# Loading inside the first normalisation, a shared clearing of the value buffer, and an earlier exponential table in the causal stage

## The diff under test

The load block goes away: its transfers are issued at the head of the normalisation's block, each chunk of x with a semaphore of its own, for which the statistics of that chunk wait; TensorE waits for the identity matrices. VectorE clears the first 11 of the 22 tiles of the local value buffer `v` ahead of the statistics, GpSimd the other 11 and then `mt`. GpSimd adds the output bias to x in 16 pieces, after the scores' maxima of item `NG` (the fifth) were read for their first head group. In the causal stage ScalarE does one exponential on a single column at its start, and copies the high part of chunk 1 after the second of its copies for chunk 2, instead of after the last one for chunk 3.

```diff
-def load_stage(nc, M, args):
...
+class Start:
+    def __init__(self, nc, M, ctx, args):
+        self.nc, self.M, self.args = nc, M, args
+        self.x_in = [ctx.enter_context(nc.semaphore(f"ld_x_in{c}")) for c in range(NC)]
+        self.ident_in = ctx.enter_context(nc.semaphore("ld_ident_in"))
+
+    def load(self, sp):
...
+        for c in range(NC):
+            sp.dma_start(M.X[:, c * TPC:(c + 1) * TPC, :], x_v[:, c * TPC:(c + 1) * TPC, :]).then_inc(self.x_in[c], 16)
+        sp.dma_start(M.identF[:, :], args["identF"]).then_inc(self.ident_in, 16)
...
-            sp.wait_ge(loaded, 16 * (NC + 3))
...
     for t in range(NT):
+        if start and t % TPC == 0:
+            link.eng.wait_ge(start.x_in[t // TPC], 16)
         last = nc.vector.bn_stats(stats[:, t, :], src[:, t, :])
...
         @block.sync
         def _(sp):
+            if start:
+                start.load(sp)
             for to, what in loads:
...
         @block.vector
         def _(dve):
+            link = Chain(dve, wiped)
+            for to, value in wipe:
+                link(nc.vector.memset(to, value))
             vector(dve)
...
         @block.tensor
         def _(pe):
+            if start:
+                pe.wait_ge(start.ident_in, 48)
...
-             clear=((mt[:, :, :, :, :], 0.0), (v[:, :, :, :], 0.0), (v[:, :, :, HD:HD + 1], 1.0)))
+             clear=((v[:, NLT // 2:, :, :], 0.0), (v[:, NLT // 2:, :, HD:HD + 1], 1.0), (mt[:, :, :, :, :], 0.0)),
+             wipe=((v[:, 0:NLT // 2, :, :], 0.0), (v[:, 0:NLT // 2, :, HD:HD + 1], 1.0)))
...
                 pool.wait_ge(w_in, 16 * len(loads))
-                nc.gpsimd.tensor_tensor(M.X[:, :, :], M.X[:, :, :], bo[:, :].unsqueeze(1).broadcast_to([P, NT, C]),
-                                        ALU.add).then_inc(biased, 1)
+                pool.wait_ge(read, AT["top", NG, 0] + 1)
+                for t in range(NT):
+                    last = nc.gpsimd.tensor_tensor(M.X[:, t, :], M.X[:, t, :], bo[:, :], ALU.add)
+                last.then_inc(biased, 1)
...
             @block.scalar
             def _(act):
+                act.wait_ge(w_in, 16 * len(loads))
+                nc.scalar.activation(o[:, 0, 0:1], sixteen[:, 0:1], ACT.Exp)
                 high_act(act, 0)
...
                         raw_act(act, c, m)
                         u = upto
-                high_act(act, 1)
+                        if c == 2 and m == 1:
+                            high_act(act, 1)
```

More of the change, by code:

```diff
@@ L51, in spread, with moments @@
     return ap.unsqueeze(2).broadcast_to([ap.shape[0], ap.shape[1], n])
-def load_stage(nc, M, args):
-    with ExitStack() as ctx:
-        loaded = ctx.enter_context(nc.semaphore("ld_loaded"))
-        block = ctx.enter_context(nc.Block())
-        x_v = args["x"].rearrange("o (t p) c -> p (o t) c", p=P)
[L61 to L67, removed]
-            sp.wait_ge(loaded, 16 * (NC + 3))
-def moments(nc, link, src, stats, t1, t2, mean, var):
+class Start:
[4 more added lines that the diff above has]
+    def load(self, sp):
+        M, args = self.M, self.args
+        x_v = args["x"].rearrange("o (t p) c -> p (o t) c", p=P)
+        for c in range(NC):
+            sp.dma_start(M.X[:, c * TPC:(c + 1) * TPC, :], x_v[:, c * TPC:(c + 1) * TPC, :]).then_inc(self.x_in[c], 16)
+        sp.dma_start(M.identF[:, :], args["identF"]).then_inc(self.ident_in, 16)
+        sp.dma_start(M.identH[:, :], args["identH"]).then_inc(self.ident_in, 16)
+        sp.dma_start(M.ln[:, :], args["ln"]).then_inc(self.ident_in, 16)
+def moments(nc, link, src, stats, t1, t2, mean, var, start=None):
     for t in range(NT):
+        if start and t % TPC == 0:
+            link.eng.wait_ge(start.x_in[t // TPC], 16)
         last = nc.vector.bn_stats(stats[:, t, :], src[:, t, :])
@@ L84, in moments, with norm_rows @@
     return nc.vector.tensor_scalar(var[:, :], var[:, :], LN_EPS, None, ALU.add)
-def norm_rows(nc, M, ctx, name, src, dst, subtract_mean):
+def norm_rows(nc, M, ctx, name, src, dst, subtract_mean, start=None):
     def sb(n, shape, dt=F32):
@@ L101, in vector @@
         link = Chain(dve, step)
-        last = moments(nc, link, src, stats, t1, t2, mean, var)
+        last = moments(nc, link, src, stats, t1, t2, mean, var, start)
         if subtract_mean:
@@ L207, in norm_stage @@
 def norm_stage(nc, M, name, src, dst, dstT, subtract_mean=True, weight=None, loads=(), loaded=None,
-               clear=()):
+               clear=(), wipe=(), start=None):
     with ExitStack() as ctx:
-        vector, scalar, done = norm_rows(nc, M, ctx, name, src, dst, subtract_mean)
+        vector, scalar, done = norm_rows(nc, M, ctx, name, src, dst, subtract_mean, start)
+        wiped = ctx.enter_context(nc.semaphore(name + "wiped"))
         turned = ctx.enter_context(nc.semaphore(name + "turned"))
@@ L2157, in build @@
         M.ps = ctx.enter_context(nc.psum_tensor("ps", [P, 8, CH], F32))
-        load_stage(nc, M, args)
+        start = Start(nc, M, ctx, args)
         if stages >= 1:
-            local_attention(nc, M, args, partial(norm_stage, nc, M, "n0_", M.X, M.xn, M.xT))
+            local_attention(nc, M, args, partial(norm_stage, nc, M, "n0_", M.X, M.xn, M.xT, start=start))
         if stages >= 2:
```

## The program it belongs to

```python
x = x + _L0_attn_ref(_layernorm(x), w_qkv, b_qkv, w_proj, b_proj)      # 16 heads of 8, windows of 32 queries, 64 keys
x = x + _L0_ffn_ref(_layernorm(x), w_gate, w_up, w_down)               # blockwise FP4 quantised, silu(gate) * up
x = x + _L1_attn_ref(_layernorm(x), w_qkv, w_out, b_out, logit_scale)  # cosine attention, 16 heads of 64
x = x + _L1_ffn_ref(_layernorm(x), ln1_w, ..., Wd)                     # causal attention (16 heads of 8, 4 for keys), then 8 experts
```

## The kernel as it stood

| what | value |
|---|---|
| median of 3 runs | 2074.27 us (2072.07 to 2074.87) |
| the profiled execution | 2067.28 us, span 2065.5 us |
| busy: TensorE / VectorE / ScalarE / GpSimd | 1827.9 / 1637.8 / 1186.5 / 348.8 us |
| mean granted TensorE clock | 0.943 of full speed |
| x, four transfers of 256 KB | 3.6 us from issue to landing (median) |
| last operation of the first variance | begins at 18.64 us, takes 0.49 us |
| scaling of the 16 tiles in the first normalisation | begins at 20.54 us, takes 4.19 us |
| GpSimd adds the output bias to x (2048 columns) | begins at 26.90 us, takes 4.50 us |
| first matmul of the local attention | 27.21 us |
| first matmul of the causal stage | 1430.48 us |
| first exponential of the causal stage | 1460.40 us |

### Profiler output for the unedited kernel

How to read it: one execution, slowest core, us unless ns; L and a number is a source line. 1 busy time by engine, 2 the same in 40 slices (tenths; PEclk the granted TensorE clock), 3 DMA queues, 4 the chain that set the end, 5 groups by cost and what they waited for, 6 DMA issues and landing times. The chain is left out here.

```text
span 2065.5 us, 33104 instructions
## 1 busy us (share of the span) xinstructions
PE 1827.9 (88%) x12722; PEld 731.9 (35%) x12722; DVE 1637.8 (79%) x2652; ACT 1186.5 (57%) x1621; POOL 348.8 (17%) x210
## 2 busy tenths in 40 slices
PE   5995555899999999999999999996988999996998
PEld 2663442333333333333333333223322222333665
DVE  6666976898888888888888888786798999874666
ACT  2331216776676676767767677552466677774222
POOL 3000003321322213222133131001500000001110
PEclk9996677999999999999999999998799999998999
DMA  1000000000000000000000000002000000000001
GB/s 54 3 2 12 0 18 25 1 1 1 1 1 1 1 1 1 1 1 1 1 1 1 1 1 1 1 1 70 1 1 1 1 1 2 1 2 2 16 24 29
DMA packets 11149, 14.68 MB, mean 7 GB/s; under 512 B 2160, under 2 KB 9072, under 8 KB 10480
## 3 DMA queue, kind: packets, MB, share of 16 engines
q1 hardware_dynamic: 10992, 12.56, 1.9%
HBM read 11.50 MB, written 1.05 MB: 6 GB/s over the span
## 5 line engine op out<-in xcount | busy, mean ns | idle before, releaser
L1242 DVE TENSOR_TENSOR ca_acc<-ca_acc,ca_prob 128x1024 f32<-128x1024 f32 x480 | 651.3, 1357 | 84.5 <-ACT ca_prob L1195 54.7
L1195 ACT ACTIVATE ca_prob<-ps,ca_shift 128x1024 f32<-128x1024 f32 x512 | 542.0, 1110 | 152.1 <-PE ps L1136 152.1
L1146 PE MATMUL ps<-ca_prob,ca_v 128*64 128x512 f32 x2048 | 496.3, 605 | 0.0
L1784 ACT ACTIVATE gq_prob<-ps 128x1024 f32<-128x1024 f32 (+3 forms) x320 | 273.2, 896 | 116.4 <-PE ps L1755 63.9
L1128 PE MATMUL ps<-ca_qhh,ca_kT 128*128 128x512 f16 x1024 | 270.7, 383 | 20.4 <-ACT ca_prob L1195 15.2
L1688 DVE TENSOR_REDUCE gq_part<-ps 128x1 f32<-128x512 f32 x384 | 240.9, 683 | 24.5 <-PE ps L1631 23.5
L1146 PEld LDWEIGHTS ps<-ca_prob,ca_v 128*64 128x64 f32 x2048 | 124.5, 136 | 256.5 <-issue 255.4
L1631 PE MATMUL ps<-gq_k,gq_qall 64*128 64x512 f16 (+3 forms) x640 | 192.1, 365 | 25.4 <-DVE gq_part L1688 14.4
L1082 POOL TENSOR_TENSOR ca_rnorm<-ca_norm,ca_minus_half 128x16 f32<-128x16 f32 x32 | 115.2, 3601 | 521.5 <-DVE ca_norm L1054 521.5
L1136 PE MATMUL ps<-ca_qlo,ca_kT 64*128 64x512 f16 x1024 | 156.3, 384 | 0.0
L1775 PE MATMUL ps<-gq_prob,gq_v 128*32 128x512 f32 (+3 forms) x1280 | 154.2, 555 | 0.5 <-ACT gq_o L1790 0.5
(11 more groups left out here) (274 smaller groups left out, 2329.8 us busy)
## 6 DMA issues: line engine op xcount, KB each, us to landing
ex_wgu<-in_mx_wgu SPq DMA_DIRECT2D x8, 256.0 KB, 2.7
ca_w<-in_ca_w SPq DMA_DIRECT2D x1, 1536.0 KB, 6.0
la_masks<-in_la_masks SPq DMA_DIRECT2D x1, 1040.0 KB, 5.2
x<-in_x SPq DMA_DIRECT2D x4, 256.0 KB, 3.6
gq_cos<-in_gq_cos SPq DMA_DIRECT2D x1, 1024.0 KB, 5.8
gq_sin<-in_gq_sin SPq DMA_DIRECT2D x1, 1024.0 KB, 7.0
ex_wd<-in_mx_wd SPq DMA_DIRECT2D x8, 128.0 KB, 2.7
out<-x SPq DMA_DIRECT2D x4, 256.0 KB, 2.5
```

The lines of the kernel that those rows point to most:

```text
L1146: last = nc.tensor.matmul(psO[c % 2][j * DH:(j + 1) * DH, :], v[n % 2][:, kt, j * DH:(j + 1) * DH], prob[:, G % HELD, j, :], start=(kt == ...
L1195: nc.scalar.activation(prob[:, G % HELD, :, :], psS[G % 2], ACT.Exp, bias=shift[:, 0:1], scale=1.0 / (K_UP * Q_UP)).then_inc(probs, 1)
L1242: nc.vector.tensor_tensor(a, a, prob[:, G % HELD, :, :], ALU.add).then_inc(added, 1)
L1784: nc.scalar.activation(prob[:, S % HELD, :, a:CH], psS[S % 2][:, :, a:CH], ACT.Exp, scale=SC).then_inc(probs, 1)
```

## Expected

The prediction took two start-up stretches, each paced by one chain of waits, as what the change acts on; 8 + 3 - 0.3 gave about 11 us less, so 2063.5 us, range 2057 to 2069.

## Measured

The kernel needs nearly the same time, 0.38% less.

The changed kernel took 2067.56 us (median of 12 executions, 2055.60 to 2076.56) against 2074.58 us for the kernel before beside it (12 executions, 2070.18 to 2083.23). The ratio is 0.9962 with a 95% interval of 0.9944 to 0.998: 7.9 us less, with an interval of 4.1 to 11.6 us (the ratios times 2074.58).

What follows compares the result with a forecast made beforehand.

Steps and rivals of the forecast that it cites:

- The direction: Whole kernel: faster by over 0.2% with chance 0.88, within 0.2% 0.09, slower 0.03.
- the main mechanism: Start-up: statistics start as chunks land and GpSimd's clearing, halved, begins near 0.8 us instead of 8.87; likeliest gain 8 us.
- the length of VectorE's clearing: Start: VectorE's half of the value buffer, estimated at 2.5 to 5 us if it runs unhindered.
- the sum: Whole kernel: 8 us from the start plus 3 from the causal stage minus 0.3 for the bias addition, about 11 us.
- The start: First normalisation: variance ready at 8.5 to 11 or near 13 us instead of 19.1; gain 6 to 10.5 us, likeliest 8.
- the other case: Start: VectorE's clearing has to stand behind GpSimd's half, and the variance is ready near 13 us.
- The causal stage: Early copy lets GpSimd go on some 5 us sooner, table's 1.28 us leave the first exponential's path; gain 3 us.
- the argument that VectorE is the busiest engine there: Causal stage: as the busiest engine, VectorE saves most of its 3.30 us wait, giving 3 us.
- The bias addition: Local stage: 16 pieces among the scores may hold up small VectorE operations, minus 0.3 us.
- the way to a slower kernel: GpSimd stalls VectorE and shifted TensorE work meets a lower clock, eating the 11 us: about 2079 us; slower 0.03.

## Review

### Why the prediction was right

The forecast was about 11 us less; measured were 7.9 us less, with an interval of 4.1 to 11.6. The direction and the main mechanism held. At the start the length of VectorE's clearing was underestimated; in the causal stage the size holds only in some executions, and the reason given for it was misread; one influence was missing from the sum.

**The main cause.** The kernel is faster because its first normalisation no longer waits for a block that only loads. Before, the statistics could not start until 7.69 us, and GpSimd's clearing, which began at the same meeting of the engines, blocked a small VectorE operation until 18.4 us. With the change the variance is ready at 11.49 us instead of 19.13 and the first projections start at 19.58 instead of 27.21. That 7.6 us stood in all four traces of kernels with the merged load and the shared clearing (19.52 to 19.58 us). The start of the change alone (merged load and shared clearing), without the causal part and the moved bias addition, took 2064.37 us against 2074.0 for the kernel before beside it, a ratio of 0.9951 (0.9929 to 0.9973).

**The start: predicted 6 to 10.5 us, likeliest 8; 7.6 measured.** The prediction left open whether VectorE's half of the clearing would run unhindered (variance ready at 8.5 to 11 us) or stand behind GpSimd's (13 us). It did not stand behind it: by their rows both clearings run at the same time for 4.0 of GpSimd's 5.25 us (1.98 to 5.98). The Trainium skill, on its page "SBUF — State Buffer" under "Who interferes with whom", says that a VectorE instruction with at most one input in SBUF, outside its modes with two ports, does not contend with GpSimd; the overlap here agrees. The same section of the Trainium skill says that an instruction that does take the shared ports waits for all of the other's instruction, and the 16-element operation that stood 7.06 us behind a GpSimd clearing agrees as well. Yet the variance came at 11.49 us, later than the 8.5 to 11: the clearing had been put at 2.5 to 5 us, and it kept VectorE from the statistics until 7.19 us, 6.5 us from the block's start at 0.73. Whether it would be shorter without GpSimd beside it, no run shows. The gain still lay inside the range, which reached down to the other case's 13 us.

**Which part of the start.** The prediction reckoned with both parts together and did not separate them. With the merged load and all of the clearing on GpSimd, the first projections started at 19.13 us; with the shared clearing and the load block kept, at 26.53. Against 27.21 in the profiled execution before, the merged load without the sharing brings 8.1 us, the shared clearing alone 0.7 (0.5 against 26.99, another trace with the load block and the clearing unshared), and both together 7.6: beside the merged load the sharing takes 0.45 back. Merging the load lets GpSimd clear from 0.73 us instead of 8.87, so that it is nearly done when VectorE comes to its small operation; the sharing removes the rest of that stand and pays for it with a wipe that holds the statistics back from 3.70 to 7.19 us. One part was not separated: every kernel here that merges the load or shares the clearing also clears the smaller buffer `mt` behind the value buffer, where the kernel before clears it first, in 1.16 us. By that row's length, as an estimate, 1.2 of the 8.1 us belong to the order, and in the old order the sharing would gain 0.7 us instead of costing 0.45; no run shows it.

**The causal stage: predicted 3 us; 3.4 to 3.7 in three of five traces, 0.0 to 0.3 in two.** The waits shrank as foreseen: with ScalarE's early copy GpSimd waited 2.98 us instead of 8.60 and VectorE 1.38 instead of 3.30 in the profiled execution, and the exponential's table load left the path. The step that failed is the argument that VectorE is the busiest engine there and so keeps most of its saved wait. Over the stage of the kernel before TensorE was busy 423.67 us and VectorE 394.94. Part of the saving also went at once: two small VectorE operations (on `gq_mt`), which now run beside GpSimd's rotations, took 0.52 and 0.68 us instead of 0.20 and 0.23, so that the first exponential came only 0.3 us earlier in the stage (46.3 us after its statistics instead of 46.6) although a load of 1.28 us was gone from before it. The shifted queries of the stage's second item came 1.6 to 1.8 us earlier in all five traces; whether that grew or vanished went with TensorE's granted clock over the next items, 0.74 or 0.66 in the same 20 us of work. So the 3.4 to 3.7 us that come near the forecast 3 are not the saved wait alone, and that they agree in size is in part luck. With the causal part alone the stage took 476.77 us against 480.16, and the whole kernel 0.9998 (0.9968 to 1.0028) of the time before.

**The bias addition: predicted 0.3 us lost; nothing measured.** The 16 pieces ran from 51.47 to 58.13 us. Two small VectorE operations beside them took 0.40 and 0.41 us instead of 0.21 and 0.24, but the lead over the kernel before, read from when an item's shifted queries are written, was 9.52 us at the item as they began and 9.49 at the next.

**What the sum left out: TensorE's clock in the local stage.** The prediction named it only as the way to a slower kernel. It works in both directions. The local stage, whose matmuls are the same in all kernels, took 144.40 us in the profiled execution of the kernel before and 150.97 and 162.06 in two other traces of kernels with the load block kept; with the merged load it took 148.57 to 154.01. So the profile that the prediction rested on was a favourable execution, 2067.28 us where the median of its kernel was 2074.58, and against it the change's lead of 9.5 us at the local stage's first item shrank to 5.35 by the end of the local stage in one execution of the change and to 0.05 in another. Over all traces the gain is still there: the statistics behind the local stage begin at 187.45, 191.45 and 204.62 us in the three with the load block kept, and at 182.10 to 189.11 in the five with the merged load. Nothing here shows that the change itself moves this clock up or down on average: the mean granted clock over the executions is 0.938 for both kernels (25 of the kernel before, 12 of the change). The 3 us between the forecast 11 and the measured 7.9 lie within the interval, and how much of them is the causal part's two levels and how much the clock's scatter was not separated.

### What to carry to other kernels

A block that only loads costs more than the load: everything that could have started at 0.7 us starts at the meeting behind it, at 7.7 us here, and a long GpSimd clearing that begins late can hold a small VectorE operation back, here for 7.06 us. Before work is split between two engines, see whether starting it earlier does not already take it off the path; here that alone was 0.45 us better than starting it earlier and splitting it, with the smaller buffer cleared last in both. Where a stage runs TensorE between its two clock levels, a difference of a few microseconds is read from the stage's landmarks in several traces and at equal granted clock, not from one pair of profiles.

### What the hardware showed beyond expectation

Matmuls at the same start can take either of two times. At 19.58 us, after the same instructions, the first four projections took 1.90 us in the change and 3.65 us with its start alone; with the shared clearing alone they took 1.90 with the bias addition beside them all the time. 1.90 and 3.65 lie nearly a factor of two apart, as the clock levels 2.4 and 1.2 GHz do. The profile's clock row reads 1.00 for these first stretches only because the trace has no record of the clock there: its first record, at 1.00, begins at 18.4 us in the change and at 25.6 us with its start alone. In the latter the matmuls behind the projections come 0.21 us apart before that moment and 0.11 us behind it, and GpSimd's bias addition had ended at 23.77. What TensorE had done before was the same, 16 transposes from about 14.2 us on. The later rise costs lead: at the first item the change was 9.5 us ahead of the kernel before, whose projections also took 3.65 us, and its start alone 6.8. The Trainium skill, on its page "TensorE: Matmul & The Clock Gate" under "What's actually happening", says that the moment of the rise depends on where the first matmul lands in a window that runs free of the kernel; by that, the same start can meet either level, and in this these traces agree. That section of the Trainium skill puts the spread of that moment at 0.5 us to either side; here the two rises lie 7.2 us apart behind the same transposes, and the measurement decides.

Over the whole kernel the scatter that goes with the clock is large: 2055.60 to 2076.56 us for the changed kernel, at mean clocks of 0.944 to 0.932.

VectorE's clearing of 5632 columns is shown as 4.75 us from 1.98 us on, but the engine had nothing else to do from the block's start at 0.73 us, and with the load block kept the row begins 1.25 us after the block's start in the same way (8.93 against 7.68). It kept the engine from its next work for about 6 us each time (0.73 to 6.73 and 7.68 to 13.68), more than its row says; whether the clearing or only its row begins late is not shown.
